# Eight iterations written out instead of a loop, with other order numbers on all engines

### Which function is being tuned?

```python
# x (64,128,256), adj (64,128,128); each time h = relu(layernorm(x))
# L0, three times, in front of everything else:
scores = leaky(si[:, :, None] + sj[:, None, :] + attn_b[l])       # masked by adj + eye
h = layernorm(x + softmax(scores) @ x, g1[l], beta1[l])
x = layernorm(h + gelu(h @ W1[l] + b1[l]) @ W2[l] + b2[l], g2[l], beta2[l])   # 256 -> 1024 -> 256
# L1: one-head graph attention
x = x + elu(softmax(mask(leaky(e_i + e_j))) @ (h @ W))
# L2: eight-head graph attention
x = x + relu(einsum(softmax(mask(leaky(a_src + a_dst + b_att))), h @ W_proj))
# L3: linear map in two directions, and a sum of bias rows picked by the labels
x = x + h + h @ (weights[0] + weights[1]).T + take(bias, adj).sum(axis=2)
```

### Which lines change?

The loop over iterations 1 to 6 becomes a Python loop: its body is written out six times, and each semaphore value in it is a constant. The numbers that place the operations in the slots are all replaced, for every engine. No operation is added or taken away and no wait is removed.

```diff
--- before.py
+++ after.py
@@ -40,49 +40,49 @@
 
 
 
-FF1_AT = (20, 21, 142, 189)
-GELU_AT = (94, 114, 390, 439)
-GH_AT = (209, 213, 428, 453)
-GL_AT = (102, 322, 334, 438)
-FF2_AT = (242, 302, 477, 503)
-FF2_LOW_AT = (419, 452, 515, 526)
-
-M_N2, M_N2_RS, M_XN, M_XB, M_X1 = 173, 86, 250, 281, 207
-M_LN0, M_LN0_RS, M_Z0, M_MASK, M_DIAG = 0, 55, 125, 247, 140
-M_SCORES, M_T, M_MAX, M_EXP = 329, 459, 437, 524
-M_ET, M_ET_COPY, M_RECIP = 546, 668, 624
-M_AGG, M_HP, M_N1_RS, M_HN = 629, 726, 743, 911
-M_HT, M_HT_COPY, M_HTH, M_HTL = 961, 1092, 1120, 1087
-
-COUNT_AT = (107, 131, 447, 456)
-TREE_AT = (426, 467)
-N_AT = (340, 836, 2238)
-N_RS = (335, 874, 2184)
-N_Z = (416, 840, 2279)
-N_ZT = (443, 947, 2260)
-N_ZT_COPY = (442, 1012, 2387)
-G3_LABELS = 7
-G1_MASK = 251
-G1_V = (471, 476, 478, 482)
-G1_V_COPY = (495, 518, 530, 562)
-G1_SCORES, G1_T, G1_MAX, G1_EXP = 510, 646, 549, 648
-G1_ET, G1_ET_COPY, G1_RECIP, G1_AGG, G1_ELU_EXP, G1_ELU = 627, 688, 680, 639, 696, 829
-
-G2_V = (1001, 1017, 1018, 1028)
-G2_V_COPY = (1034, 1056, 1095, 1106)
-G2_BT, G2_BT_COPY = 1037, 1125
-G2_SUM = (1322, 1533, 1757, 1957)
-G2_LEAKY = (1353, 1556, 1849, 1988)
-G2_MAX = (1391, 1567, 1869, 1995)
-G2_EXP = (1537, 1800, 1989, 2057)
-G2_ET = (1517, 1748, 1963, 2109)
-G2_ET_COPY = (1599, 1825, 2049, 2075)
-G2_AGG = (1691, 1885, 2064, 2127)
-G2_AGG_COPY = (1803, 1991, 2058, 2105)
-G2_BACK, G2_X3 = 2141, 2208
-G3_CNT, G3_CNT_COPY, G3_RES = 2236, 2318, 2372
-G3_OUT = (2312, 2321, 2373, 2374)
-G3_SUM = (2376, 2384)
+FF1_AT = (24, 29, 161, 225)
+GELU_AT = (109, 131, 390, 443)
+GH_AT = (191, 211, 444, 468)
+GL_AT = (99, 309, 361, 387)
+FF2_AT = (343, 383, 434, 527)
+FF2_LOW_AT = (352, 506, 526, 529)
+
+M_N2, M_N2_RS, M_XN, M_XB, M_X1 = 204, 96, 256, 274, 110
+M_LN0, M_LN0_RS, M_Z0, M_MASK, M_DIAG = 19, 10, 57, 327, 296
+M_SCORES, M_T, M_MAX, M_EXP = 423, 472, 428, 566
+M_ET, M_ET_COPY, M_RECIP = 571, 684, 749
+M_AGG, M_HP, M_N1_RS, M_HN = 717, 751, 793, 853
+M_HT, M_HT_COPY, M_HTH, M_HTL = 963, 1106, 1136, 970
+
+COUNT_AT = (154, 185, 435, 449)
+TREE_AT = (397, 451)
+N_AT = (360, 847, 2316)
+N_RS = (367, 818, 2162)
+N_Z = (374, 855, 2320)
+N_ZT = (433, 986, 2369)
+N_ZT_COPY = (464, 997, 2396)
+G3_LABELS = 102
+G1_MASK = 269
+G1_V = (450, 454, 456, 486)
+G1_V_COPY = (498, 528, 546, 548)
+G1_SCORES, G1_T, G1_MAX, G1_EXP = 512, 636, 483, 680
+G1_ET, G1_ET_COPY, G1_RECIP, G1_AGG, G1_ELU_EXP, G1_ELU = 659, 698, 662, 731, 722, 776
+
+G2_V = (1044, 1051, 1072, 1086)
+G2_V_COPY = (1030, 1058, 1113, 1125)
+G2_BT, G2_BT_COPY = 1126, 1128
+G2_SUM = (1252, 1529, 1787, 2006)
+G2_LEAKY = (1343, 1559, 1837, 2009)
+G2_MAX = (1431, 1571, 1868, 2020)
+G2_EXP = (1553, 1744, 1935, 2074)
+G2_ET = (1586, 1818, 1975, 2130)
+G2_ET_COPY = (1658, 1924, 2059, 2089)
+G2_AGG = (1736, 1899, 2122, 2156)
+G2_AGG_COPY = (1794, 1945, 2077, 2111)
+G2_BACK, G2_X3 = 2157, 2275
+G3_CNT, G3_CNT_COPY, G3_RES = 2234, 2385, 2384
+G3_OUT = (2389, 2391, 2395, 2398)
+G3_SUM = (2392, 2394)
 
 PIECES_AT = ((-3, 60), (-3, 270), (-1, 330), (0, 40), (0, 260), (1, 60), (1, 260), (2, 60), (3, 60), (4, 60), (5, 60), (6, 60))
 
@@ -520,7 +520,7 @@
                 slot(0, o)
             for o in range(SL):
                 slot(0, o)
-            with eng.Fori(1, ITS - 1) as it:
+            for it in range(1, ITS - 1):
                 for o in range(SL):
                     slot(it, o)
             for o in range(SL):
```

### What does the profiler show before the change?

The page is one execution under the profiler, slowest core; times in us unless marked ns, Lnnn a source line. Parts: engine busy times, 40 slices in busy tenths (PEclk is TensorE's granted clock), DMA queues, the critical chain, the costliest instruction groups (busy, mean ns, idle before and its releaser), DMA issues.

```text
span 2071.3 us, 44563 instructions
## 1 busy us (share of the span) xinstructions
PE 1880.2 (91%) x14821; PEld 1754.9 (85%) x14821; DVE 1607.6 (78%) x5361; ACT 1592.5 (77%) x4098; POOL 926.6 (45%) x863
## 2 busy tenths in 40 slices
PE   4999999999999899999999989999999999999755
PEld 3899888988899888988989888998889889898634
DVE  7775977778877987788877887778877898776765
ACT  2877797877979788796878869787787978787463
POOL 2445553454444454455534553444534455344200
PEclk8999999999999999999999999999999999999966
DMA  3301010110001111011101100011110111001011
GB/s 113 104 11 42 6 47 22 48 49 26 27 22 60 37 36 37 27 42 33 47 22 45 52 25 28 22 60 37 36 37 23 46 32 47 22 32 42 21 41 41
DMA packets 69495, 79.96 MB, mean 39 GB/s; under 512 B 4380, under 2 KB 59780, under 8 KB 69252
## 3 DMA queue, kind: packets, MB, share of 16 engines
q1 hardware_dynamic: 68864, 76.62, 11.9%
q10 hardware_dynamic: 388, 0.29, 0.1%
HBM read 68.24 MB, written 8.65 MB: 37 GB/s over the span
## 4 chain that ended last, share of the span: by engine, by line
PE 44%; ACT 18%; DVE 17%; issue 15%; POOL 6%; DMA 0%; ACTq 0%; POOLq 0%; DVEq 0%
PE ps L1472 14%; PE ps L1491 9%; ACT u L911 5%; PE ps L1325 5%; PE ps L1506 4%; ACT gf L946 3%; POOL gl L764 3%; PE ps L1453 3%; PE ps L1340 2%; DVE st L982 2%; PE ps L1496 2%; PE ps L1412 2%; ACT L946 2%; DVE u L1098 2%; POOL rstd L725 1%
## 5 line engine op out<-in xcount | busy, mean ns | idle before, releaser
L764 POOL TENSOR_TENSOR gl<-gf,gh 128x512 fp32r<-128x512 f32 x384 | 514.7, 1345 | 233.3 <-ACT gh L958 231.9
L725 POOL TENSOR_TENSOR rstd<-mv,mhalf 128x2 f32<-128x2 f32 (+1 forms) x269 | 228.2, 850 | 647.8 <-DVE mv L988 647.8
L946 ACT ACTIVATE gf<-ps,cols 128x256 f32<-128x256 f32 x768 | 320.8, 476 | 76.1 <-PE ps L1472 74.8
L1472 PE MATMUL ps<-hTh,W1h 128*128 128x256 f32 x1536 | 321.7, 291 | 4.6 <-ACT gf L946 3.1
L1472 PE MATMUL ps<-hTh,W1l 128*128 128x256 f32 x1536 | 310.3, 284 | 0.0
L1472 PE MATMUL ps<-hTl,W1h 128*128 128x256 f32 x1536 | 310.0, 284 | 0.0
L1491 PE MATMUL ps<-W2h,gh 128*128 128x258 f32 x1536 | 279.2, 304 | 4.0 <-DVE wx L1009 2.3
L1506 PE MATMUL ps<-W2h,gl 128*128 128x258 f32 x1536 | 244.6, 292 | 7.7 <-issue 7.7
L1491 PE MATMUL ps<-W2l,gh 128*128 128x258 f32 x1536 | 246.8, 283 | 0.0
L1472 PEld LDWEIGHTS ps<-hTh,W1h 128*128 128x128 f32 x1536 | 238.5, 191 | 9.4 <-ACT gf L946 8.8
L1472 PEld LDWEIGHTS ps<-hTl,W1h 128*128 128x128 f32 x1536 | 238.5, 190 | 0.0
(11 more groups left out here) (239 smaller groups left out, 4073.3 us busy)
## 6 DMA issues: line engine op xcount, KB each, us to landing
u<-target_rows SPq DMA_DIRECT2D x60, 512.0 KB, 4.1
xc<-in_x_dram SPq DMA_DIRECT2D x64, 128.0 KB, 4.1
xt<-in_x_dram SPq DMA_DIRECT2D x16, 512.0 KB, 4.6
out_dram<-V SPq DMA_DIRECT2D x15, 512.0 KB, 3.2
u<-in_L_gnn_W_dram SPq DMA_DIRECT2D x12, 512.0 KB, 3.7
adjM<-in_adj_dram SPq DMA_DIRECT2D x32, 128.0 KB, 2.2
adjT<-in_adj_dram SPq DMA_DIRECT2D x15, 256.0 KB, 3.9
xc<-target_rows SPq DMA_DIRECT2D x4, 512.0 KB, 3.9
```

Source lines behind the costliest of these rows:

```text
L725: pool.tensor_tensor(rstd[i][:, :], mv[i][:, :, 1], mhalf[:, 0:ng[i]], ALU.pow).then_inc(out_ready.sem, 1)
L764: pool.tensor_tensor(gl[:, (FP * o + p) % NS, :], gf[:, (FP * o + p) % NG, :], gh[:, (FP * o + p) % NS, :].bitcast(F32), ALU.subtract).the ...
L946: i = act.activation(gf[:, (FP * o + p) % NG, c * CM:(c + 1) * CM], ps[:, FF1 + p % 2, c * CM:(c + 1) * CM], ACT.Gelu, bias=b1T[:, l, 2 * ...
L1472: ins = pe.matmul(ps[:, FF1 + p % 2, c % 2 * CM:(c % 2 + 1) * CM], w[:, l, k, c * P:(c + 1) * P], v[s % 2][:, k, :], start=(i == 0 and k = ...
```

### How fast was the old version?

| | before |
|---|---|
| median of 3 runs | 2072.44 us (2072.22 to 2074.83) |
| the profiled execution | 2073.07 us, span 2071.3 us |
| PE (TensorE) busy | 1880.2 us, 91% |
| PEld (weight loads) | 1754.9 us, 85% |
| DVE (VectorE) | 1607.6 us, 78% |
| ACT (ScalarE) | 1592.5 us, 77% |
| POOL (GpSimd) | 926.6 us, 45% |
| granted TensorE clock, mean | 0.973 |
| instructions counted | 44563 |
| instruction queues q8 and q14 | 2.13 MB and 0.93 MB, 0.4% and 0.1% of the DMA engines |

### What happened to the run time?

Change in run time: +0.46%.

The kernel after takes 2083.76 us (median of 5 runs, 2081.57 to 2086.05), the kernel before 2074.83 us beside it (5 runs, 2072.22 to 2076.02). The ratio is 1.0046, with a 95% interval of 1.0035 to 1.0056: slower by about 9 us, where 2040 us was forecast.

The account below looks back on a forecast made before the run. TensorE, busy 91% of the span, was taken to bound the kernel. From 2072 us, 24 us for writing out the loop and 8 us for the new order's waits were subtracted, giving 2040 us, range 2008 to 2066 us.

Parts of the forecast that it names:

- TensorE's work does not change, so only its idle time can: Premise for TensorE, busy 91% of the span: its matmul work stays the same, so only idle time could shrink.
- Writing out saves 24 us: Loop over iterations 1 to 6: without jumps and register work, 4 of 5 us credited per iteration, 6 x 4 = 24 us.
- The five jumps: Jumps back of the loop: first matmul behind each about 1.6 us late (6.4 us in 4 waits), included in the 24 us.
- The new order saves 8 us of waits: TensorE's waits on ScalarE's copies of L2 aggregates, about 40 us for six iterations: a fifth, 8 us, credited as saved.
- Waits taken away tend to come back: Caution that they return at the next dependency; the reason for crediting only a fifth, 8 us, of the aggregates' copy waits.
- The way to a slower kernel: GpSimd's last low part ahead of the rsqrt delays TensorE 0.6 us in 96 segments: 58 us, ending at 2098 us.

### Why was the prediction wrong?

**The main cause of the outcome.** The new order makes TensorE's clock halve in the middle of the kernel. With the loop written out in both, the old order takes 2060.74 us and the new one 2083.76 us, 23.0 us more. The trace of the first lacks the records of 16 matmuls (L1330, 512 columns), which add 3.4 us to the busy time of the second. Without them in both, TensorE's busy time rises by 18.2 us (1877.2 to 1895.4 us) and the rest of the span by 4.7 us (2058.9 - 1877.2 = 181.7 us, and 2081.8 - 1895.4 = 186.4 us): most of the loss is matmuls that run slower, not waits that are longer. All 14821 are recorded before and after the whole change, and there the busy time rises by 18.7 us (1880.2 to 1898.9 us). Between 260 and 1730 us the old order has no stretch at half clock and the new one has 15, 51.2 us; at half speed 51.2 us lose at most 25.6 us. With twelve transposes that compute nothing put into the wait ahead of the transposes back, 16 times in the kernel, the new order got 14.4 us faster, and with the wait on L1's exponentials filled too it took 2066.07 us and had no half-clock stretch there; the same twelve transposes in the old order, where no clock drop stood behind the wait, won nothing (4.9 us slower).

**"TensorE's work does not change, so only its idle time can."** This is the step that failed. The matmuls are the same, but the time of each depends on the clock, and here the clock fell behind waits that stood close together or were longer. The prediction took the busy time as fixed and had no term for it; it rose by 18.7 us. The profile before held the warning: its clock is 1.00 through the middle, so there was something to lose, and its last 150 us, full of waits, run at 0.73.

**Writing out saves 24 us.** Right in its sign, too large in size. Alone it saved 13 us (2073.79 to 2060.74 us), all of it idle time: without the 16 matmuls that lack records, TensorE is busy 1876.9 us with the loop and 1877.2 us without. The five jumps were read rightly: 7.7 us of TensorE's waits, all gone; the remaining 5 us no row explains. The 24 us came from 245 us for an iteration of the loop against 240 us for a written-out one. The second was close: with the loop written out alone, every 576th FF1 matmul starts 240.7 us after the last one. The first was misread, as the loop's iteration is 242.6 us long. A window of 245 us with 576 matmuls is not an iteration; another window of that length in the kernel before holds 593:

```profile
1240.00:1485.00 245.00, 78.12 (x593) 73.06 (x594) 1.00 0.13 39
```

**The new order saves 8 us of waits.** The forecast wait did shrink: that on the aggregates' copies from 38.0 to 28.9 us between 260 and 1730 us. But TensorE's listed waits there, without the jumps', are 73.6 us before and 74.1 us after: a wait on the copy of transposed weights (8.8 us) came in, and that on L1's exponentials went from 7.1 to 14.9 us. "Waits taken away tend to come back" was written down, and yet 8 us were credited. The sum of the waits gave nothing back, and the new order as a whole cost 23.0 us with the loop written out (19.0 us with the loop kept).

**The way to a slower kernel.** The prediction named GpSimd's low part standing ahead of the rsqrt, and priced it at 58 us. GpSimd's wait on ScalarE's copies did grow, from 231.9 to 283.4 us, but TensorE's idle time fell, from 191.1 to 182.9 us, so it is not what made the kernel slower. The direction was right, the mechanism was another.

**Which waits went ahead of the lower clock.** A single wait of 2.50 us was followed by it in 5 of 6 cases between 260 and 1730 us, and three waits of 0.21, 0.73 and 1.78 us with 1.7 us of matmuls between them in 10 of 12. In the kernel before, all 29 waits above 1.1 us there are 1.17 to 1.80 us long, and only one, of 1.78 us at a jump, was followed by it. The Trainium skill, "TensorE: Matmul & The Clock Gate", section "Why this matters for your kernels", advises against idle gaps between bursts of matmuls in the middle of a kernel, because the clock then falls back to its lower level; the rows agree for the waits named first. The same page, section "HAM oscillation — how this bites in real kernels", counts half of the throttled time as lost. By that an estimate for the 51.2 us here is 25.6 us, and the busy time rose by 18.2 us.

**What stays open.** The two halves of the change, measured alone, add up to 3 to 6 us less than the whole, about what the noise allows. Also open are the 5 us between the new order with both waits filled and the old order without filling, which the filling itself may cost, since filling one wait made the old order 4.9 us slower, and why the lower clock came in 10 of 12 and 5 of 6 cases and not in all. That three waits close together brought it, and not the 0.15 us by which the longest of the three had grown, is argued from the kernel before, where none of six single waits of 1.70 to 1.80 us (TensorE on VectorE's z) had the lower clock behind it; no run changed the distance of the waits alone.

### What carries over to other kernels?

When an order is changed in a kernel that TensorE bounds, do not add up its waits alone: look in the timeline at how long each wait is and which ones stand side by side, and at the clock column of short windows behind them. The sum of the waits (73.6 and 74.1 us here) does not show a loss of this kind. To learn whether a wait costs by its length or by the clock, fill it with matmuls into a free PSUM bank, and do the same where no clock drop stands behind the wait: if only the first gets faster by doing more, and its windows at half clock go, it is the clock. Writing out a loop of a few long iterations takes away its jumps; here that gave back 7.7 us of TensorE's waits at five of them, and 13 us in all. Take the length of an iteration from the distance of two like instructions, not from a window that happens to hold the right number of them.

### What did the runs show of the hardware?

- Twelve useless transposes in each of 16 waits (1.78 us long where looked at) made the kernel 14.4 us faster; the work behind them started at the same time and ran at 1.10 us instead of 1.97 us.
- A jump back of the loop cost TensorE 1.5 us and VectorE 3.1 us each (7.7 and 15.6 us in five). The Trainium skill, "Advanced Engine Details and Errata", section "Control Flow Timing", puts a compare-and-branch at about 108 ns; TensorE's pause at a jump, from the last matmul ahead of it to the first behind it, is more than ten times that in the trace (1.34 to 1.78 us).
- The program with the six iterations written out did not load the instruction queues more: they moved 2.69 MB (1.93 and 0.76) against 3.06 MB (2.13 and 0.93) with the loop.
